# Attention scores in three slots of two PSUM banks instead of two; value products and later query tiles in one bank each, with a ScalarE copy-out and half of the scaling on GpSimd

**Profiler page.** One profiled execution on the slowest core, in us unless ns is written; L12 is line 12 of the kernel. 1 busy time (PEld: TensorE's weight loads), 2 busy tenths in 40 slices (PEclk: granted clock), 3 DMA queues, 4 the chain that ended last, 5 costly groups with the idle time before them and its releaser, 6 DMA issues.

```text
span 2631.2 us, 33185 instructions; the slowest of 8 cores (2618.9 to 2631.2 us)
## 1 busy us (share of the span) xinstructions
PE 2436.0 (93%) x10560; PEld 1116.1 (42%) x10560; DVE 1279.3 (49%) x1992; ACT 743.5 (28%) x1741; POOL 45.2 (2%) x27
## 2 busy tenths in 40 slices
PE   8979979898898988469899999999999999999997
PEld 3434424444444443234344444444444444444443
DVE  1123227776776777635434444444444444444446
ACT  0033326555555555421121111111111111111113
POOL 0000000000000001110000000000000000000002
PEclk9989989999999999679999999999999999999999
DMA  9579655689778678885554433344433344333323
GB/s 297 157 121 196 136 142 129 140 161 184 145 152 184 149 178 165 189 181 150 168 194 167 167 145 144 144 151 168 162 144 144 144 159 167 155 144 144 145 111 128
DMA packets 428167, 417.88 MB, mean 159 GB/s; under 512 B 364768, under 2 KB 365024, under 8 KB 396384
## 3 DMA queue, kind: packets, MB, share of 16 engines
q1 hardware_dynamic: 393152, 327.16, 43.4%
q10 hardware_dynamic: 34848, 88.62, 12.9%
HBM read 319.23 MB, written 8.39 MB: 125 GB/s over the span
## 4 chain that ended last, share of the span: by engine, by line
PE 76%; DVE 8%; DMA 5%; issue 5%; ACT 3%; SPq 2%; ACTq 1%; DVEq 0%
PE ps L850 34%; PE ps L828 16%; PE ps L386 7%; PE ps L464 4%; PE ps L376 4%; PE ps L695 4%; DMA pt<-pr 4%; DVE nst L492 3%; PE ps L448 3%; DVE pr L535 3%; PE ps L429 2%; SPq L677 2%; ACT pr L564 1%; DMA qz<-qh 1%; PE ps L428 1%
## 5 line engine op out<-in xcount | busy, mean ns | idle before, releaser
L850 PE MATMUL ps<-yT,w 128*128 128x512 f16 x4096 | 896.7, 380 | 9.4 <-DVE w L912 9.4
L850 PEld LDWEIGHTS ps<-yT,w 128*128 128x128 f16 x4096 | 401.4, 98 | 495.1 <-issue 13.7
L492 DVE TENSOR_REDUCE nst<-ps 128x1 f32<-128x1024 f32 (+1 forms) x320 | 355.6, 1114 | 217.5 <-PE ps L429 216.9
L828 PE MATMUL ps<-wd,gated 128*128 128x512 f16 x2048 | 452.5, 379 | 1.6 <-DVE f L933 1.6
L564 ACT ACTIVATE pr<-ps,nst 128x1024 f16<-128x1024 f32 (+1 forms) x320 | 329.2, 1029 | 365.9 <-DVE nst L492 347.9
L920 DVE TENSOR_TENSOR gated<-gsil,ps 128x512 f16<-128x512 f16 x128 | 88.0, 688 | 655.6 <-PE ps L850 655.6
L464 PE MATMUL ps<-wqg,xqr 128*128 128x512 f32 x768 | 391.6, 605 | 0.0
L874 ACT ACTIVATE gsil<-ps 128x512 f16<-128x512 f32 x128 | 76.4, 597 | 1101.4 <-PE ps L850 1101.4
L930 DVE SCALAR_TENSOR_TENSOR f<-ps,f 128x512 f32<-128x512 f32 x480 | 331.3, 691 | 83.4 <-DVE f L930 57.5
L828 PEld LDWEIGHTS ps<-wd,gated 128*128 128x128 f16 x2048 | 200.1, 98 | 244.2 <-issue 3.6
L429 PE MATMUL ps<-kvt,qz 128*128 128x512 f16 x576 | 197.7, 401 | 77.4 <-ACT pr L564 77.3
(11 more groups left out here) (72 smaller groups left out, 884.9 us busy)
## 6 DMA issues: line engine op xcount, KB each, us to landing
fst<-wg SPq DMA_DIRECT2D x64, 1024.0 KB, 7.0
fst<-wu SPq DMA_DIRECT2D x64, 1024.0 KB, 9.0
fst<-wd SPq DMA_DIRECT2D x64, 1024.0 KB, 4.9
stg<-xT ACTq DMA_DIRECT2D x24, 1024.0 KB, 10.9
xqr<-xqt ACTq DMA_DIRECT2D x96, 256.0 KB, 3.3
wost<-wo ACTq DMA_DIRECT2D x64, 256.0 KB, 4.7
wqg<-wq ACTq DMA_DIRECT2D x48, 256.0 KB, 6.9
xqc<-xqc SPq DMA_DIRECT2D x16, 512.0 KB, 14.6
```

What stands on the lines that cost most here:

```text
L492: VE.tensor_reduce(n1, sm, axis=AX, op=OP.min).then_inc(mn, 1)
L828: i = TE.matmul(ps[:, 4 + do, :], gatedT[t % 8][:, 128 * tt:128 * (tt + 1)], wd16[t % 8][:, 512 * do:512 * (do + 1)], start=(j == 0), stop ...
L850: i = TE.matmul(ps[:, bank + n % 2, :], w16[(2 * t + k) % 4][:, c, :], yT[:, c, 512 * h:512 * (h + 1)], start=(c == 0), stop=(c == 15))
```

**Old kernel.**

- median of 3 runs: 2634.09 us (2632.16 to 2647.65)
- the profiled execution: its own time, and its span: 2632.36 us, 2631.2 us
- spans of the eight cores: 2618.9 to 2631.2 us
- TensorE busy, whole span: 2436.0 us (93%)
- VectorE, ScalarE, GpSimd busy: 1279.3, 743.5, 45.2 us
- score product (L429), value product (L448), query product (L464), mean of one: 401, 278, 605 ns
- minimum (L492), exponential (L564), scaling (L535), mean of one: 1114, 1029, 544 ns
- 430 to 1030 us: TensorE, VectorE, ScalarE busy: 529.0, 429.6, 337.4 us of 600
- the same stretch: busy share of the 16 DMA engines, by 100 us: 0.71, 0.94, 0.70, 0.86, 0.70, 0.85
- 1070 to 1100 us: TensorE busy, granted clock: 13.5 us of 30, 0.61

**Reference program.**

```python
# attention, 16 query heads of 128, 4 key/value heads
q = rmsnorm((x @ Wq).reshape(b, s, H, DH), q_gamma)
k = rmsnorm((x @ Wk).reshape(b, s, KVH, DH), k_gamma)
v = (x @ Wv).reshape(b, s, KVH, DH)
scores = einsum('bqhd,bkhd->bhqk', q, repeat(k)) * DH ** (-0.5)   # causal mask
attn = softmax(scores)
a = einsum('bhqk,bkhd->bqhd', attn, repeat(v)).reshape(b, s, H * DH) @ Wo + x
x = layernorm(x + a)
# feed-forward
f = (silu(x @ w_gate.T) * (x @ w_up.T)) @ w_down.T
x = layernorm(x + f)
```

**Modification.** Scores get six banks, three slots of two, so the scores of step `m` wait for the exponential of step `m - 3`. The value products of all units share bank 6, and the query tiles share bank 7. To free bank 7 soon, ScalarE copies each finished query tile to a new float32 SBUF tile `qraw`, and the squares and the scaling of the query tile read that copy. `qraw` takes the place of one probability buffer (14 instead of 15). The plan leaves three steps between the last product of a query tile and the first of the next one, and at least three steps between the last value product of a unit and the first of the next. The scaling of the probabilities is split by head: VectorE scales the first head of each pair and GpSimd the second, each with a semaphore of its own (`sc0`, `sc1`).

```diff
--- before.py
+++ after.py
@@ -24,7 +24,7 @@
 
 BASE = 2304
 KB = 1024
-P_SLOTS = 15
+P_SLOTS = 14
 PT_SLOTS = 8
 Q_START, Q_END = 10, 508
 PV_LAG = 9
@@ -54,8 +54,18 @@
             n += self.pair[m // 2][2]
             self.blk.append(n)
 
-        self.fill = [max(0, min(384, (b - Q_START) * 384 // (Q_END - Q_START)))
-                     for b in self.blk]
+
+        self.fill = []
+        k, free = 0, 0
+        for m in range(self.NM):
+            want = max(0, min(384, (self.blk[m] - Q_START) * 384 // (Q_END - Q_START)))
+            step = 2 if self.pair[m // 2][2] == 2 else 1
+            for _ in range(step + 1):
+                if k < want and (k % 16 or m >= free):
+                    k += 1
+                    if k % 16 == 0:
+                        free = m + 3
+            self.fill.append(k)
         self.pc_at = []
         for k in range(96):
             self.pc_at.append(min(m for m in range(self.NM) if self.fill[m] >= 4 * (k + 1)))
@@ -66,7 +76,12 @@
             b = max(b, self.blk[2 * self.q0[u + 1] - 1] + PV_LAG)
             for q in range(self.q0[u], self.q0[u + 1]):
                 late = [m for m in range(self.NM) if self.blk[m] >= b]
-                self.pv_at.append(late[0] if late else self.NM)
+                m = late[0] if late else self.NM
+                if q and q == self.q0[u]:
+                    m = min(self.NM, max(m, self.pv_at[-1] + 3))
+                elif q:
+                    m = max(m, self.pv_at[-1])
+                self.pv_at.append(m)
                 b += self.pair[q][2]
 
     def end(self, u):
@@ -115,6 +130,7 @@
     pr16 = [at(f"pr{i}", [128, 1024], F16, (152 + 2 * i) * KB) for i in range(P_SLOTS)]
     khat = [at(f"khat{i}", [128, 512], F16, (160 + i) * KB) for i in range(4)]
     q0raw = at("q0raw", [128, NT, 512], F32, 164 * KB)
+    qraw = at("qraw", [128, 512], F32, 180 * KB)
     qh = [at(f"qh{i}", [128, 512], F16, (182 + i) * KB) for i in range(2)]
     ksq = [at(f"ksq{i}", [128, 512], BF16, (160 + i) * KB) for i in range(4)]
     qsq = [at(f"qsq{i}", [128, 512], BF16, (182 + i) * KB) for i in range(2)]
@@ -187,8 +203,8 @@
     q_tr = [sem(f"q_tr{i}") for i in range(2)]
     xq_in = [sem(f"xq_in{i}") for i in range(3)]
     wq_in = [sem(f"wq_in{i}") for i in range(4)]
-    s_mm, mn, ex, nm_ok, f_ok, pd, ls, comb, sc, pv_mm, z_cp = (
-        sem(n) for n in ("s_mm", "mn", "ex", "nm_ok", "f_ok", "pd", "ls", "comb", "sc",
+    s_mm, mn, ex, nm_ok, f_ok, pd, ls, comb, sc0, sc1, q_cp, pv_mm, z_cp = (
+        sem(n) for n in ("s_mm", "mn", "ex", "nm_ok", "f_ok", "pd", "ls", "comb", "sc0", "sc1", "q_cp",
                          "pv_mm", "z_cp"))
     pt_in = [sem(f"pt_in{i}") for i in range(PT_SLOTS)]
     wo_in = [sem(f"wo_in{i}") for i in range(4)]
@@ -416,8 +432,8 @@
             if G == 0:
                 for s in range(4):
                     TE.wait_ge(k_tr[s], 16 * (g + 1))
-        if m >= 2:
-            TE.wait_ge(ex, m - 1)
+        if m >= 3:
+            TE.wait_ge(ex, m - 2)
         else:
             TE.wait_ge(k_ev, 29 + m)
             TE.wait_ge(v_cp, 29 + m)
@@ -425,8 +441,8 @@
             k0 = 1024 * c + 512 * kb
             diagonal = 2 * c + kb == g
             if diagonal:
-                TE.matmul(ps[:, 2 * (m % 2) + kb, :], eye[:], mask[:], start=True, stop=False)
-            i = TE.matmul(ps[:, 2 * (m % 2) + kb, :], qz[:, h, 128 * g:128 * (g + 1)],
+                TE.matmul(ps[:, 2 * (m % 3) + kb, :], eye[:], mask[:], start=True, stop=False)
+            i = TE.matmul(ps[:, 2 * (m % 3) + kb, :], qz[:, h, 128 * g:128 * (g + 1)],
                           kvt[:, G, 0, k0:k0 + 512], start=not diagonal, stop=True)
         i.then_inc(s_mm, 1)
 
@@ -435,12 +451,12 @@
         G, g, h0 = pl.unit[u]
         TE.wait_ge(pt_in[q % PT_SLOTS], 32 * (q // PT_SLOTS + 1))
         if c == 0:
-            if u >= 2:
-                TE.wait_ge(z_cp, u - 1)
+            if u:
+                TE.wait_ge(z_cp, u)
             else:
-                TE.wait_ge(k_ev, 31)
-            TE.wait_ge(v_cp, min(NKT, max(31, 4 * (g + 1))))
-        zo = ps[:, 4 + u % 2, 0:256].rearrange("p (h d) -> p h d", h=2)
+                TE.wait_ge(k_ev, NKT)
+                TE.wait_ge(v_cp, NKT)
+        zo = ps[:, 6, 0:256].rearrange("p (h d) -> p h d", h=2)
         last = 4 * (g + 1)
         for k in range(4 * nb):
             kt = 8 * c + k
@@ -454,14 +470,14 @@
         t, c = k // 16, k % 16
         if c == 0:
             TE.wait_ge(xq_in[t % 3], 64 * (t // 3 + 1))
-            if t >= 2:
-                TE.wait_ge(q_ev, t + 7)
+            if t:
+                TE.wait_ge(q_cp, t)
             else:
                 TE.wait_ge(k_ev, NKT)
                 TE.wait_ge(v_cp, NKT)
         if c % 4 == 0:
             TE.wait_ge(wq_in[c // 4], 64 * (t // 8 + 1))
-        i = TE.matmul(ps[:, 6 + t % 2, :], xqr[t % 3][:, c, :], wqg[:, c, :],
+        i = TE.matmul(ps[:, 7, :], xqr[t % 3][:, c, :], wqg[:, c, :],
                       start=(c == 0), stop=(c == 15))
         if c % 4 == 3:
             i.then_inc(q_pc, 1)
@@ -486,7 +502,7 @@
 
     def minima(m):
         u, c, nb = pl.pair[m // 2]
-        sm = ps[:, 2 * (m % 2):2 * (m % 2) + nb, :].rearrange("p b n -> p (b n)")
+        sm = ps[:, 2 * (m % 3):2 * (m % 3) + nb, :].rearrange("p b n -> p (b n)")
         n1 = nst[:, u % 4, m % 2, c:c + 1]
         VE.wait_ge(s_mm, m + 1)
         VE.tensor_reduce(n1, sm, axis=AX, op=OP.min).then_inc(mn, 1)
@@ -504,6 +520,8 @@
 
         n = chunks(u)
         VE.wait_ge(ex, pl.end(u) + 1)
+        if u >= 4:
+            VE.wait_ge(sc1, pl.q0[u - 3])
         if n == 1:
             VE.reciprocal(linv[:, u % 4, :], ell[:, u % 4, :, 0]).then_inc(comb, 1)
             return
@@ -522,35 +540,35 @@
     unit_end = {pl.end(u): u for u in range(NU)}
     q_done = [pl.pc_at[4 * t + 3] for t in range(24)]
 
-    def scale(m):
+    def scale(E, m, done):
 
         u, c, nb = pl.pair[m // 2]
-        if m == 2 * pl.q0[u]:
-            VE.wait_ge(comb, u + 1)
+        if c == 0:
+            E.wait_ge(comb, u + 1)
         pm = pr16[m % P_SLOTS][:, 0:512 * nb]
         li = linv[:, u % 4, m % 2:m % 2 + 1]
         if chunks(u) == 1:
-            VE.tensor_scalar(pm, pm, li, 1.0, op0=OP.mult, op1=OP.mult).then_inc(sc, 1)
+            E.tensor_scalar(pm, pm, li, 1.0, op0=OP.mult, op1=OP.mult).then_inc(done, 1)
         else:
-            VE.tensor_scalar(pm, pm, fac[:, u % 4, m % 2, c:c + 1], li,
-                             op0=OP.mult, op1=OP.mult).then_inc(sc, 1)
+            E.tensor_scalar(pm, pm, fac[:, u % 4, m % 2, c:c + 1], li,
+                            op0=OP.mult, op1=OP.mult).then_inc(done, 1)
 
     def vector_attn():
         k = 0
-        for m in range(NM + 5):
+        for m in range(NM + 6):
             if m < NM:
                 minima(m)
             if m in unit_end and chunks(unit_end[m]) > 1:
                 least(unit_end[m])
             if m - 1 in unit_end:
                 combine(unit_end[m - 1])
-            for i in range(3 if m < NM else 8):
+            for i in range(2 if m < NM else 4):
                 if k < NM and pl.end(pl.pair[k // 2][0]) <= m - 1:
-                    scale(k)
-                    k += 1
+                    scale(VE, k, sc0)
+                    k += 2
             for t in range(24):
-                if q_done[t] == m - 4:
-                    q_evict(8 + t, ps[:, 6 + t % 2, :])
+                if q_done[t] == m - 5:
+                    q_evict(8 + t, qraw[:])
 
     def probabilities(m):
         u, c, nb = pl.pair[m // 2]
@@ -562,7 +580,7 @@
             q = (m - P_SLOTS) // 2
             SE.wait_ge(pt_in[q % PT_SLOTS], 32 * (q // PT_SLOTS + 1))
         SE.activation(pr16[m % P_SLOTS][:, 0:512 * nb],
-                      ps[:, 2 * (m % 2):2 * (m % 2) + nb, :].rearrange("p b n -> p (b n)"),
+                      ps[:, 2 * (m % 3):2 * (m % 3) + nb, :].rearrange("p b n -> p (b n)"),
                       ACT.Exp, scale=-1.0, bias=nst[:, u % 4, m % 2, c:c + 1],
                       accum_out=ell[:, u % 4, m % 2, c:c + 1]).then_inc(ex, 1)
 
@@ -570,7 +588,8 @@
 
         SE.wait_ge(nm_ok, f_count[u] // 2)
         if u >= 4:
-            SE.wait_ge(sc, pl.end(u - 4) + 1)
+            SE.wait_ge(sc0, pl.q0[u - 3])
+            SE.wait_ge(sc1, pl.q0[u - 3])
         for i in range(2):
             SE.activation(fac[:, u % 4, i, 0:chunks(u)], nst[:, u % 4, i, 0:chunks(u)],
                           ACT.Exp, scale=-1.0, bias=nmin[:, u % 4, i:i + 1]).then_inc(f_ok, 1)
@@ -579,7 +598,7 @@
         G, g, h0 = pl.unit[u]
         SE.wait_ge(pv_mm, pl.q0[u + 1])
         SE.copy(qz[:, h0:h0 + 2, 128 * g:128 * (g + 1)],
-                ps[:, 4 + u % 2, 0:256].rearrange("p (h d) -> p h d", h=2)).then_inc(z_cp, 1)
+                ps[:, 6, 0:256].rearrange("p (h d) -> p h d", h=2)).then_inc(z_cp, 1)
 
 
```

(22 more changed lines are left out.)

**Effect.** Slower: a run takes 1.7% more time than it did.

The changed kernel took 2685.30 us (median of 4 runs; before, beside it, 2640.87 us). The ratio to the kernel before is 1.0173, with a 95% interval of 1.0117 to 1.0229: it is slower. In some executions pairs of cores run 100 to 200 us at a granted clock of 0.81, so beside the ratios this part gives the lengths of two stretches on all eight cores of the profiled execution, and says where some of them ran at 0.81 (in the two executions of this table none did).

A forecast was written before the change was run, and what follows sets the result against it. The prediction took TensorE to bound the attention stage, busy for 529 of 600 us from 430 to 1030 us. It summed 35 + 5 - 15 = 25 us saved, giving 2609 us, range 2588 to 2642 us.

The forecast's parts named there:

- the charge for the side effects: Attention stage: 15 us charged for tighter-packed DMA, TensorE tied to ScalarE copies by single banks, and GpSimd disturbing VectorE.
- The gain of the third slot: Attention, 430 to 1030 us: 35 of 45.9 us that scores and masks wait for exponentials should go.
- Near the end of attention 5 us were forecast: After 1030 us: third slot shortens 35.9 us of exponential waits, mostly returning as transpose waits; 5 us saved.
- The GpSimd part: Attention's probability scaling: GpSimd's scaling disturbs VectorE's; no size of its own, included in the 15 us charge.
- The rival named as strongest: Attention: slow or queued GpSimd scalings delay transposes; 35 us waits against 15 us saved, 2654 us; slower by over 1% 0.17.
- As forecast, VectorE gained little: Probability scaling: if each GpSimd scaling holds up a VectorE one, VectorE gains nothing from giving half away.
- The estimate of 1.0 us for a GpSimd scaling: Probability scaling in attention: one GpSimd scaling estimated at 1.0 us, judged by GpSimd casts in the trace before.

The follow-up runs named there:

- run 100: Not a run label: words of "pairs of cores run 100 to 200 us at a granted clock of 0.81", a time span in some executions.

**Why the prediction was wrong.**

The change was forecast to save 25 us (2609 us, range 2588 to 2642 us), and it took 2685 us, 1.7% more than before.

**The main cause is the pause in the query products that the single query bank brings, with the copy behind it too late.** Query products are what keeps TensorE busy while minimum and exponential run. The new plan starts every query tile three steps after the last product of the one before, so that the scores of three steps follow each other with no query product between. The kernel before with these pauses alone, and nothing else changed, needed 697.0 us from first to last query product instead of 656.0 us; with one query bank, the copy and one probability buffer less as well, 716.0 us. The whole change made the stretch 46 us longer (702.4 us), which is nearly the whole loss. In the changed kernel the pause does not show as a wait of scores, because three slots let TensorE issue the scores of the pause at once. It then meets the next query product and waits for ScalarE to copy the last tile out: 34.2 us in 16 waits. With the copy one step earlier in ScalarE's program, and all else of the change in place, that wait was 0.3 us, the stretch 658.5 us and the ratio to the kernel before 1.0024.

**The step that failed is the charge for the side effects.** The prediction put 15 us on all of these together: fuller DMA engines, TensorE tied to copies on ScalarE, and GpSimd disturbing VectorE. With the changed kernel's scores held back to the pace of two slots, so that only the side effects are left, this stretch took 712.3 us on the four cores whose clock did not go to 0.81: they cost 56 us there. The query side put into the kernel before cost 60 us, the plan of the pauses by itself 41 us, which the prediction did not mention at all, though the diff shows it. The price could have been estimated. From the trace of before, the minima of three steps take 3.3 us (1.1 us each), and VectorE has scalings besides, while the scores of three steps took TensorE 1.5 us in the kernel after. The timelines show 2.7 and 3.9 us of waiting in one pause, and there are 23.

**The clock was left out.** Of the 56 us lost on the slowest core, 26 us are the same 2357 matmuls at a granted clock of 0.93 instead of 0.99. On that core of the kernel before, no wait of TensorE in this stretch was longer than 3.2 us, those for exponentials 0.7 us in the mean and at most 2.4 us, and the clock stayed at 0.99. After a gap of 4 us the next six query products took 4.51 us instead of 2.74 us, 1.8 us more, so that this wait cost nearly half of its own length again.

**The gain of the third slot was right in kind, and less than a third of its size.** 35 us were forecast for this stretch. The waits of scores for exponentials did fall, from 47.4 to 19.2 us, but the idle time as a whole did not. Scores held back to two slots made the stretch 712.3 us instead of 702.4 us, so the slot brought 10 us there. Its worth hangs on the copy: with the copy one step earlier three slots carry TensorE across the pauses (658.5 us), while the query side in the kernel before, with two slots, needed 716.0 us although only 0.8 us of that were waits for the copy. Near the end of attention 5 us were forecast, and the change took 108.7 us where the kernel before took 106.1 us; with GpSimd's scaling taken out of the change it took 101.1 us (96.4 to 109.4), so GpSimd may have eaten the gain.

**The GpSimd part was right in kind and too small, and it is the second cause.** With GpSimd's scaling taken out of the changed kernel the ratio was 1.0103 instead of 1.0173, with intervals that overlap. But six of its eight profiled cores ran some 150 us of the stretch of query products at a granted clock of 0.81, which no core of the changed kernel did. On the other two this stretch took 679.6 and 687.0 us against 702.4 us, the late part of attention 96.4 and 99.1 us against 108.7 us, and the whole program 2630.6 and 2652.2 us against 2667.3 to 2682.0 us. So in the changed kernel GpSimd's scaling costs roughly 20 to 40 us in all; in the kernel before, the same split alone cost some 8 us. This and the 44 us of the late copy add up to more than the loss: they overlap. The rival named as strongest was a GpSimd that holds up transposes, ending at 2654 us. That is not how it came: without GpSimd's scaling the waits for transposes were 25.7 and 30.5 us, within the 19.9 to 31.9 us of the changed kernel. What fell were the waits of scores for exponentials, from 19.2 to 26.3 us to 14.2 and 12.9 us. As forecast, VectorE gained little from giving half of the scaling away: its mean scaling rose from 544 to 871 ns, so half of the scalings still cost it 120.0 us where all had cost 141.7 us. The estimate of 1.0 us for a GpSimd scaling was too low; it took 1.4 us. The Trainium skill, page "SBUF — State Buffer", section "SBUF: two separate sides", says that GpSimd and a VectorE instruction in a two-port mode lock each other out of a shared port pair for a whole instruction; the longer VectorE scalings, of up to 1481 ns beside GpSimd's 1406 ns, agree with it, though no run here shows the lock itself.

Open: the 19 us between the pauses alone (697.0 us) and the whole query side (716.0 us), for which the copy, the later squares and the fourteenth buffer stand together; the waits for transposes are part of it (on the cores that did not run at 0.81, 21.0 to 35.4 us with the whole query side, 14.0 to 22.5 us with the pauses alone). Open too is by which waits GpSimd's scaling costs more in the changed kernel than in the kernel before. What the single value bank costs was not tried by itself; its waits were 8.9 us.

**What to carry to other kernels.**

Work that fills another chain's latency must be spread without holes: before a buffer count is cut, ask what TensorE will do in the steps that the cut leaves empty, and multiply by the number of such holes. A deeper queue ahead of an engine moves its waits to the next thing that is tied to a step number, so whatever frees that thing has to move forward in its engine's program as well; with both, the stretch with its holes took 658.5 us here, against 656.0 us without them. Long waits on TensorE are charged once more through the clock: here one of 4 us made the next products 1.8 us longer, while 65 waits of 0.7 us in the mean left the clock of the stretch at 0.99. And before two runs are compared, look at the granted clock of each core: a median over cores of which six ran at 0.81 for a while hid 15 us or more.

**What the runs showed of the hardware.**

- A gap of 3.9 us on TensorE was followed by more than 3 us at the lower clock level (0.61 in the mean of the next 4.4 us), and so was, in another kernel, a pause in which TensorE was busy for 1.2 of 4.2 us (0.64 over the next 4.7 us). Six float32 products of 128x512 then took 4.51 and 4.04 us instead of 2.74 us.
- In five of the eight profiled executions pairs of cores ran some 100 to 200 us of the stretch of query products at a granted clock of 0.81. With GpSimd's scaling taken out, from 391 to 553 us, core 1 got through 499 matmuls at a mean clock of 0.80 and core 2 through 556 at 0.95.
- A GpSimd tensor_scalar over 128x1024 float16 with two per-partition operands took 1406 ns in the mean (5.57 us for four back to back), while its cast of 128x2048 float32 to float16 took 1886 to 1894 ns in the mean, less per element. VectorE's scaling beside it took 865 ns for the same shape.
